# First self attention: queries and keys by 512-column matmuls over four tiles, V projected tile by tile inside the first pass

## Chip, cores and metric

One Trainium2 chip, all 8 of its cores. Every core runs the same program on the whole input up to the stages changed here; the time of a run is the device time of the slowest core, in microseconds. A profile shows one execution, on its slowest core.

## The reference

Four attention layers follow each other on an activation `x` of 4 x 1024 tokens x 320 features (4096 token rows, 32 tiles of 128). The change lies in the first self attention of the second layer (L1). Cut to that:

```
def fq_sym(x, bits=8):
    qmax = 127.0
    delta = max(max(abs(x)), 1e-8) / qmax
    return clip(round(x / delta), -128, qmax) * delta

def fq_zero(x, bits=8):
    delta = max(max(x), 1e-8) / 255.0
    return clip(round(x / delta), 0, 255) * delta

def attention(x, ctx, Wq, Wk, Wv, Wo, bo, heads=20):      # ctx is x here
    q, k, v = fq_sym(x @ Wq), fq_sym(ctx @ Wk), fq_sym(ctx @ Wv)
    scores = einsum('bhnd,bhmd->bhnm', q, k) * 16 ** -0.5
    w = fq_zero(softmax(scores))
    return einsum('bhnm,bhmd->bhnd', w, v) ... @ Wo + bo

x = x + attention(layer_norm(x, ln1_g, ln1_b), same, Wq1, Wk1, Wv1, Wo1, bo1)
```

The step `delta` of q, of k and of v is one number each, from the largest magnitude in the whole tensor. So all of q and k must exist before the first score, and all of v before v can be rounded. The step of the probabilities is one number too, so a first pass over all scores finds each row's maximum and sum, and a second pass computes the rounded probabilities and their product with v.

## The kernel before, in words

The functions are called by `self_attention_1` one after the other; each is one or more blocks in which the five engines run their own instruction lists and wait for each other's semaphores. A block ends when all engines have reached its end.

`project_qkv` (stage s1q, lines 679 to 800). Work goes in 16 groups of two tiles (`QKV_TILES = 2`). VectorE normalises a tile into `xn` (L708); TensorE transposes it into `ps_t`, three 128x128 transposes (`turn`, L734); ScalarE applies gain and shift and writes `xT` (`affine`, L778). The 320 features are three chunks: two of 128 rows and one of 64. The last one is stored twice, on the lower and on the upper 64 partitions, so that two half-height matmuls of different outputs can run beside each other. TensorE then computes seven outputs of a group (`products`): five of the 640 query and key columns, 256 tokens wide (`s1q_ps<-s1q_xT,s1x_wqk`), and two of V, one per tile, 320 columns wide (`s1q_ps<-s1x_wv,s1q_xT`). The whole-height products are L754, the half-height ones L760. They use a ring of six PSUM banks that ScalarE empties into `qk` and `vall` (L786, L789); VectorE takes the largest magnitude of each group (`largest`, L713 and L716). Between the halves of a group the tiles of the next one are turned. SP stores x to DRAM meanwhile.

`qkv_steps` turns these maxima into the steps of q, k and v, with one all-reduce over the partitions on POOL.

`row_maxima` (stage s1m) is the first pass. q and k are rounded in chunks of 128 features: the first by VectorE, the rest by POOL (`round_chunk`, L889 to L902); SP stores each to the DRAM tensor `ints` (L907) and loads them back as stacks per group of four heads (L842). There are 640 rows of scores of 128x1024 (20 groups of 32). For each, TensorE makes two 48-row bf16 matmuls (L946) into one of four PSUM slots, VectorE takes the row maxima (L957), ScalarE the exponentials and their sums (L963), which frees the slot: TensorE waits for the exponential of four rows back. After its last chunk POOL rounds V (L981, L983), fills the stacks that the second pass needs (L989), and SP loads them.

`shift_rows` works out the second pass's constants, `attend` is the second pass; in it POOL copies the V of a head group into `vs` (`gather`, L1153).

The later `f` stage (the feed-forward, L1637 and L1640) and the second layer's attention (`s2a`, L2473 scores and L2515 V) are not touched; rows of theirs are shown further down. L1637 are 128-row products of 512 columns, L1640 half-height ones.

Of the kernel before, what the change touches and what calls it, by code (L numbers as in the profile page):

```python
# [653 lines left out]
class QkvWeights:  # L654
# [3 lines left out]
    def __init__(self, st, A, gname, bname, qname, kname, vname):  # L658
        self.wqk, self.wv = st.sb("wqk", [P, 3, QK]), st.sb("wv", [P, 3, D])
# [15 lines left out]
QKV_GROUPS = NT // QKV_TILES


def project_qkv(nc, st, weights, qk, vall, absmax, x_dram):
# [4 lines left out]
    G, W = QKV_TILES, QKV_TILES * P  # L683
    RING = 6
    OUTS = QKC + G
    HALVES = [range(0, 4), range(4, OUTS)]
    wqk, wv, gain, shift = weights.wqk, weights.wv, weights.gain, weights.shift
    xn, xT = st.sb("xn", [P, G, DP]), st.sb("xT", [P, 2, 3, W])
    ps_t, ps = st.ps("ps_t", [P, 2, 512]), st.ps("ps", [P, RING, 512])
    normed, turned, made, projected, copied, x_stored = (st.sem(n) for n in (  # L690
        "normed", "turned", "made", "projected", "copied", "x_stored"))
    with nc.Block() as block:
# [2011 lines left out]
```

## Time and profile before

| | us |
|---|---|
| median of 3 timed runs | 2809.64 |
| lowest and highest of them | 2807.55, 2833.08 |
| span of the profiled execution, slowest core | 2804.4 |
| spans of the other cores in it | 2785.5 to 2797.7 |
| mean granted TensorE clock of the cores | 0.769 to 0.774 |
| TensorE busy | 2280.0 |
| VectorE busy | 1878.4 |
| ScalarE busy | 1744.4 |
| POOL busy | 414.8 |

The span runs from the first instruction to the last; the timed runs also hold what lies around it. Their median is 5.2 us above this execution's span. Engines are PE (TensorE), PEld (its weight loads), DVE (VectorE), ACT (ScalarE), POOL and SP (the engine that issues the DMAs). A clock of 1.00 is 2.4 GHz, 0.50 is 1.2 GHz.

### The profile page before, as it was taken

The page shows a single profiled execution, that of the slowest core. Times are in us where ns is not written, and L with a number is a line of the kernel's source. Part 1 is how long each engine was busy: PE and PEld are TensorE (multiplying, and loading weights), DVE is VectorE, ACT ScalarE, POOL GpSimd, SP SyncE. Part 2 cuts the span into 40 slices and gives each one's busy share as a digit, 9 for nine tenths or more (in the row PEclk, how much of TensorE's full clock was granted, in tenths as well). Part 3 has the DMA queues.
Part 4 walks back from the last instruction along what each step waited for, and adds up shares of the span by engine and source line. Part 5 has one row for each costly group of instructions (what it writes and reads, how often), then busy time and mean ns, then how long its engine had stood idle before and what let it go on. Part 6 is the DMA issues. An engine that isn't in the chain of part 4 may idle for free. (4 is left out here: it accounts for less than half of the span.)

```text
span 2804.4 us, 26517 instructions; the slowest of 8 cores (2785.5 to 2804.4 us)
## 1 busy us (share of the span) xinstructions
PE 2280.0 (81%) x8556; PEld 869.1 (31%) x8620; DVE 1878.4 (67%) x2694; ACT 1744.4 (62%) x2689; POOL 414.8 (15%) x399
## 2 busy tenths in 40 slices
PE   6998992999999999957799798885439987686797
PEld 3455771111111111111134343343023563112444
DVE  1286333999999999967799797975961113573414
ACT  1222441999999999979999898982932021443302
POOL 1011003211112150000010100002920012001001
PEclk9999996555555555579999999997569956797697
DMA  5012001011011110011111112110150002102000
GB/s 148 17 40 86 28 1 53 28 47 36 22 49 38 45 38 27 34 22 41 37 32 32 47 38 49 36 36 19 56 161 14 0 0 91 38 20 84 26 0 10
DMA packets 61412, 113.91 MB, mean 41 GB/s; under 512 B 10013, under 2 KB 45917, under 8 KB 56253
## 3 DMA queue, kind: packets, MB, share of 16 engines
q1 hardware_dynamic: 61273, 112.21, 13.3%
q8 instruction: 69, 1.13, 0.2%
q14 instruction: 70, 0.57, 0.1%
HBM read 78.14 MB, written 26.12 MB: 37 GB/s over the span
## 5 line engine op out<-in xcount | busy, mean ns | idle before, releaser
L946 PE MATMUL s1m_ps_rows<-s1m_mks,s1m_mqs 48*128 48x512 bf16 x1280 | 658.9, 617 | 114.3 <-DMA s1m_mks<-ints 50.3
L957 DVE TENSOR_REDUCE s1r_ntops<-s1m_ps_rows 128x1 f32<-128x1024 f32 x640 | 724.1, 1205 | 33.8 <-PE s1m_ps_rows L946 33.8
L963 ACT ACTIVATE s1m_ps_rows<-s1m_ps_rows,s1r_ntops 128x1024 f32<-128x1024 f32 x640 | 696.4, 1088 | 39.3 <-DVE s1r_ntops L957 39.3
L1307 ACT ACTIVATE s1a_w<-s1a_ps_keys 128x1024 f32<-128x1024 f32 x640 | 594.2, 1117 | 50.5 <-PE s1a_ps_keys L1218 45.6
L1322 DVE TENSOR_SCALAR s1a_wq<-s1a_w 128x1024 bf16<-128x1024 f32 x640 | 436.1, 706 | 102.2 <-ACT s1a_w L1307 99.8
L1218 PE MATMUL s1a_ps_keys<-s_arena 128*128 128x512 bf16 x1218 | 364.0, 387 | 43.1 <-ACT s1a_w L1307 25.3
L946 PEld LDWEIGHTS s1m_ps_rows<-s1m_mks,s1m_mqs 48*128 48x128 bf16 x1280 | 82.9, 108 | 689.9 <-ACT s1m_ps_rows L963 617.1
L2586 DVE TENSOR_REDUCE s2a_halves<-s2a_ps_m 128x1 f32<-128x512 f32 x160 | 102.3, 685 | 81.5 <-PE s2a_ps_m L2473 80.4
L1232 PE MATMUL s1a_ps_z<-s1a_wq,s1a_vs 128*32 128x512 bf16 x1280 | 128.7, 393 | 32.5 <-DVE s1a_zs L1328 17.3
L1218 PEld LDWEIGHTS s1a_ps_keys<-s_arena 128*128 128x128 bf16 x1280 | 91.6, 98 | 196.7 <-ACT s1a_w L1307 116.1
L963 ACT ACTIVATION_READ_ACCUMULATOR s1m_ps_rows<-s1m_ps_rows,s1r_ntops 128x1 f32 x640 | 123.3, 193 | 0.0
L2553 ACT ACTIVATE s2a_w<-s2a_ps_s 128x1024 f32<-128x1024 f32 x80 | 78.6, 1023 | 70.0 <-PE s2a_ps_s L2492 69.9
L1705 DVE SCALAR_TENSOR_TENSOR f_inner<-f_ps_a,w_b,f_act_g 128x512 f32<-128x512 f32 x30 | 22.5, 751 | 130.0 <-ACT f_act_g L1678 130.0
L1678 ACT ACTIVATE f_act_g<-f_ps_g,w_b 128x512 f32<-128x512 f32 x30 | 20.6, 687 | 120.7 <-PE f_ps_a L1640 120.7
L2208 PE MATMUL k1s_ps_s<-s_arena,k1s_q_int 128*128 128x512 bf16 (+1 forms) x94 | 42.6, 543 | 62.9 <-ACT k1s_q_int L2220 62.9
L778 ACT ACTIVATE s1q_xT<-s1q_ps_t,s1x_shift,s1x_gain 128x128 f32<-128x128 f32 x96 | 36.9, 455 | 88.9 <-PE s1q_ps_t L734 88.9
L889 POOL TENSOR_SCALAR s_arena<-s_arena,s_inv 128x1024 f32<-128x1024 f32 x19 | 21.2, 1117 | 447.2 <-DMA ints<-s1m_stage 437.7
L1232 PEld LDWEIGHTS s1a_ps_z<-s1a_wq,s1a_vs 128*32 128x32 bf16 x1280 | 33.3, 93 | 171.7 <-issue 83.8
L754 PE MATMUL s1q_ps<-s1q_xT,s1x_wqk 128*128 128x256 f32 x320 | 79.7, 397 | 3.0 <-ACT s1q_xT L778 1.7
L2473 PE MATMUL s2a_ps_m<-s2a_ks,s2a_qs 96*128 96x512 bf16 x160 | 64.5, 436 | 21.2 <-DVE s2a_halves L2586 10.7
L364 ACT ACTIVATE s_arena<-s_arena 128x384 f32<-128x384 f32 x32 | 16.8, 524 | 99.5 <-DVE s_arena L392 99.5
L336 PE MATMUL l_ring<-s_arena 128*128 128x384 f32 (+1 forms) x192 | 75.1, 512 | 4.0 <-DMA s_arena<-in_xT_dram 4.0
(296 smaller groups left out, 3073.4 us busy)
## 6 DMA issues: line engine op xcount, KB each, us to landing
s_arena<-ints SPq DMA_DIRECT2D x40, 384.0 KB
ints<-s1m_stage SPq DMA_DIRECT2D x12, 768.0 KB, 16.9
s1m_mqs<-ints SPq DMA_DIRECT2D x20, 384.0 KB
s1m_mks<-ints SPq DMA_DIRECT2D x20, 384.0 KB
s1x_X<-in_x_dram SPq DMA_DIRECT2D x4, 1280.0 KB, 14.9
x<-s1x_X SPq DMA_DIRECT2D x4, 1280.0 KB, 10.2
s_arena<-s1a_zs SPq DMA_DIRECT2D x80, 64.0 KB, 2.8
exps<-k1s_e SPq DMA_DIRECT2D x8, 640.0 KB, 2.9
```

Of the source, the lines that this page charges most:

```text
L336: last = nc.tensor.matmul(ps_s[:, j, 0:W], xT[j][0:kc, c, :], wqk[0:kc, c, ds(n // TB, 1), :], start=c == 0, stop=c == 2)
L754: nc.tensor.matmul(out, left(slice(0, P), c), right(slice(0, P), c), start=c == 0, stop=False)
L946: last = nc.tensor.matmul(ps[:, m % 4, c * 512:(c + 1) * 512], qs[n % 2][:, h, t * P:(t + 1) * P], ks[n % 2][:, h, c * 512:(c + 1) * 512], ...
L957: dve.tensor_reduce(ntops[:, m:m + 1], ps[:, m % 4, :], AX_X, ALU.max, negate=True).then_inc(topped, 1)
L963: act.activation(ps[:, m % 4, :], ps[:, m % 4, :], ACT.Exp, bias=ntops[:, m:m + 1], accum_out=sums[:, m:m + 1]).then_inc(exped, 1)
L1218: last = nc.tensor.matmul(ps_s[:, m % SB, a * 512:(a + 1) * 512], ks[n % 2][:, h, kt * P:(kt + 1) * P], qs[n % 2][:, h, qh * 512:(qh + 1) ...
L1232: last = nc.tensor.matmul(ps_z[32 * h:32 * h + 32, :], vs[:, n % 2, h, kt, :], wq[:, (2 * step + h // 2) % 6, (h % 2) * 512:(h % 2 + 1) * ...
L1307: act.activation(w[:, n % 4, :], ps_s[:, n % SB, :], ACT.Exp).then_inc(exped, 1)
L1322: dve.tensor_scalar(wq[:, n % 6, :], w[:, n % 4, :], MAGIC, MAGIC, ALU.add, ALU.subtract).then_inc(rounded, 1)
L2473: nc.tensor.matmul(ps_m[:, m % 2, :], qs[g % NB][0:nr, h, t * P:(t + 1) * P], ks[g % NB][0:nr, h, half * 512:(half + 1) * 512], start=True ...
L2553: act.activation(w[:, 2 * (kt % 2) + p, :], ps_s[:, p, :], ACT.Exp, scale=float(DH) ** -0.5).then_inc(exped, 1)
L2586: dve.tensor_reduce(halves[:, g % 2].rearrange("p n a -> p (n a)")[:, m:m + 1], ps_m[:, m % 2, :], AX_X, ALU.max).then_inc(h_topped, 1)
```

## The change

The projection makes only queries and keys, in 8 groups of four tiles: an output is 512 columns wide. Five outputs per group, 40 in all, go in pairs: the whole-height products of two outputs with at most one tile's transposes behind each (`turns`), and then the two half-height ones side by side. ScalarE writes the turned tile's two whole chunks into the place where V will stand (`turned_x` is `vall`), and the third into `x3`, from where POOL copies 64x64 quarters into the same place. The turned, scaled x thus stays where it is: row chunk 2 of tile n lies as tokens 0 to 63 on the lower and tokens 64 to 127 on the upper 64 partitions.

V is projected in `row_maxima`, into the same ring of four slots as the rows: 24 tiles before the first row, and one after each of rows 20, 40, ... 160 (`VALUES_AHEAD, VALUES_EVERY = 24, 20`). A tile is two whole-height products of 320 columns and two of 64 rows by 64 tokens each. ScalarE copies the result over the tile's x. VectorE takes the largest magnitude of every four tiles: six times before the first row, twice behind row 449; from there the step of v follows in three small operations, with an all-reduce on POOL between. POOL rounds V once that step is there. `wv` is loaded in the block before. V now lies as tile by column, no longer as head by tile.

```diff
-QKV_TILES = 2
+QK_TILES = 4
+QK_GROUPS = NT // QK_TILES
...
+    def first_pair(s):
+        return QKC * s // 2
+    def turns(j, i):
+        for s in range(QK_GROUPS - 1):
+            n = 2 * (j - first_pair(s)) + i
+            if 0 <= n < G and j < first_pair(s + 1):
+                return G * (s + 1) + n
+        return None
...
+        @block.gpsimd
+        def _(pool):
+            for n in range(NT):
+                s, i = divmod(n, G)
+                pool.wait_ge(made, n + 1)
+                for half in range(2):
+                    rows, cols = slice(64 * half, 64 * half + 64), slice(i * P + 64 * half, i * P + 64 * half + 64)
+                    last = pool.tensor_copy(turned_x[rows, n, 2 * P:D], x3[rows, s % 2, cols])
+                last.then_inc(kept, 1)
...
+            def whole_rows(o):
+                s, k = divmod(o, QKC)
+                if k == 0:
+                    pe.wait_ge(made, G * (s + 1))
+                if o >= RING:
+                    pe.wait_ge(copied, o - RING + 1)
+                for c in range(2):
+                    nc.tensor.matmul(ps[:, o % RING, :], wqk[:, c, k * P:(k + 1) * P], main_rows(turned_x, G * s, G, c),
+                                     start=c == 0, stop=False)
...
-            for s in range(QKV_GROUPS):
-                products(s)
+            for j in range(OUTS // 2):
+                for i in range(2):
+                    whole_rows(2 * j + i)
+                    n = turns(j, i)
+                    if n is not None:
+                        turn(n)
+                for i in range(2):
+                    rest_rows(2 * j + i, i)
...
+VALUES_AHEAD, VALUES_EVERY = 24, 20
+def row_jobs():
+    first = [("value", n) for n in range(VALUES_AHEAD)]
+    for m in range(BH * TB):
+        first.append(("row", m))
+        n, left = divmod(m, VALUES_EVERY)
+        if left == VALUES_EVERY - 1 and VALUES_AHEAD + n < NT:
+            first.append(("value", VALUES_AHEAD + n))
+    return first
...
+            def values(n, q):
+                bank = ps[:, q % RING, 0:D]
+                for c in range(2):
+                    nc.tensor.matmul(bank, vall[:, n, c * P:(c + 1) * P], wv.tile[:, c, :], start=c == 0, stop=False)
+                for half in range(2):
+                    r = slice(64 * half, 64 * half + 64)
+                    last = nc.tensor.matmul(ps[r, q % RING, 0:D], vall[r, n, 2 * P:D], wv.tile[r, 2, :], start=False, stop=True)
+                last.then_inc(v_made, 1)
...
+            pe.wait_ge(wv.loaded, wv.total)
+            for q, (what, n) in enumerate(work):
+                if q >= RING:
+                    before, number = work[q - RING]
+                    pe.wait_ge(v_copied if before == "value" else exped, number + 1)
+                if what == "value":
+                    values(n, q)
+                else:
+                    rows_of(n, q)
...
+            for i in range(ahead_tops):
+                value_tops(i)
             for m in range(T * NG):
                 dve.wait_ge(scored, m + 1)
-                dve.tensor_reduce(ntops[:, m:m + 1], ps[:, m % 4, :], AX_X, ALU.max, negate=True).then_inc(topped, 1)
+                dve.tensor_reduce(ntops[:, m:m + 1], ps[:, place[m] % RING, :], AX_X, ALU.max, negate=True).then_inc(topped, 1)
+                if m == T * (NG - 6):
+                    for i in range(ahead_tops, NT // VT):
+                        value_tops(i)
+                    dve.wait_ge(v_topped, NT // VT)
+                    dve.tensor_reduce(v_most[:], v_tops[:], AX_X, ALU.max).then_inc(v_step, 1)
+                if m == T * (NG - 4):
+                    dve.wait_ge(v_whole, 1)
+                    dve.tensor_scalar(v_delta, v_all[:], 1e-8, 1.0 / QMAX, ALU.max, ALU.mult).then_inc(v_step, 1)
...
+            pool.wait_ge(v_step, 1)
+            pool.partition_all_reduce(v_all[:], v_most[:], P, RMAX).then_inc(v_whole, 1)
+            pool.wait_ge(v_step, 3)
```

TensorE's list in the projection, before, from the start of a group of two tiles:

```order
L754 MATMUL s1q_ps<-s1q_xT,s1x_wqk 128x256 x8
L734 MATMUL s1q_ps_t<-ident,s1q_xn 128x128 x3
L760 MATMUL s1q_ps<-s1q_xT,s1x_wqk 128x256 x4
L754 MATMUL s1q_ps<-s1q_xT,s1x_wqk 128x256 x2
L754 MATMUL s1q_ps<-s1x_wv,s1q_xT 128x320 x4
L734 MATMUL s1q_ps_t<-ident,s1q_xn 128x128 x3
L760 MATMUL s1q_ps<-s1q_xT,s1x_wqk 128x256
L760 MATMUL s1q_ps<-s1x_wv,s1q_xT 128x320 x2
```

And now, two rounds of two outputs, the second output of the first round being the first of a group:

```order
L761 MATMUL s1q_ps_t<-ident,s1q_xn 128x128 [waits s1q_made,s1q_normed]
L761 MATMUL s1q_ps_t<-ident,s1q_xn 128x128 x2
L772 MATMUL s1q_ps<-s_arena,s1x_wqk 128x512 [waits s1q_made]
L772 MATMUL s1q_ps<-s_arena,s1x_wqk 128x512
L761 MATMUL s1q_ps_t<-ident,s1q_xn 128x128 [waits s1q_made,s1q_normed]
L761 MATMUL s1q_ps_t<-ident,s1q_xn 128x128 x2
L778 MATMUL s1q_ps<-s1q_x,s1x_wqk 128x512 x2
L772 MATMUL s1q_ps<-s_arena,s1x_wqk 128x512 [waits s1q_copied]
L772 MATMUL s1q_ps<-s_arena,s1x_wqk 128x512
L761 MATMUL s1q_ps_t<-ident,s1q_xn 128x128 [waits s1q_made,s1q_normed]
L761 MATMUL s1q_ps_t<-ident,s1q_xn 128x128 x2
```

The V products are gone from here, the products of queries and keys are twice as wide and half as many, and the moving side is the arena in which V will stand.

TensorE's list in the row stage: the end of the 24 V tiles and the first rows, then the first V tile among the rows (`s1m_wv` are V's weights, `s1m_mqs` and `s1m_mks` the stacks of q and k):

```order
L998 MATMUL s1m_ps_rows<-s1m_wv,s_arena 128x320 [waits s1m_m_v_copied]
L998 MATMUL s1m_ps_rows<-s1m_wv,s_arena 128x320
L1001 MATMUL s1m_ps_rows<-s1m_wv,s_arena 64x320 x2
L1010 MATMUL s1m_ps_rows<-s1m_mks,s1m_mqs 128x512 [waits s1m_m_loaded0,s1m_m_v_copied]
L1010 MATMUL s1m_ps_rows<-s1m_mks,s1m_mqs 128x512
...
L1010 MATMUL s1m_ps_rows<-s1m_mks,s1m_mqs 128x512 [waits s1m_m_exped]
L1010 MATMUL s1m_ps_rows<-s1m_mks,s1m_mqs 128x512
L998 MATMUL s1m_ps_rows<-s1m_wv,s_arena 128x320 [waits s1m_m_exped]
L998 MATMUL s1m_ps_rows<-s1m_wv,s_arena 128x320
L1001 MATMUL s1m_ps_rows<-s1m_wv,s_arena 64x320 x2
L1010 MATMUL s1m_ps_rows<-s1m_mks,s1m_mqs 128x512 [waits s1m_m_exped]
```

Before, the list of this stage began with the first row of scores, and held nothing but rows.

## Rows read from the trace of the kernel before

**Rows 1.** The page: the TensorE clock granted, 40 slices of 70 us, in tenths.

```profile
PEclk9999996555555555579999999997569956797697
```

**Rows 2.** Busy time by stretch: projection, row stage. Columns: from:to, us, engines, PEclk, DMA.

```profile
276.00:430.00 154.00, 152.75 (x748) 112.98 (x746) 51.94 (x86) 66.53 (x200) 0.00 (x0) 1.00 0.07 23
480.00:1190.00 710.00, 646.57 (x1256) 81.40 (x1256) 708.36 (x627) 707.10 (x1251) 131.16 (x104) 0.50 0.11 37
```

**Rows 3.** Timeline of PE in the projection. Columns: start us, us long, what.

```profile
331.99 3.72 PE L754 MATMUL s1q_ps<-s1q_xT,s1x_wqk 128*128 128x256 f32 x16
335.55 0.49 PE L734 MATMUL s1q_ps_t<-ident,s1q_xn 128*128 128x128 f32 x3
335.97 1.13 PE L760 MATMUL s1q_ps<-s1q_xT,s1x_wqk 64*128 64x256 f32 x8
...
338.00 2.32 PE L754 MATMUL s1q_ps<-s1x_wv,s1q_xT 128*128 128x320 f32 x8
340.15 0.49 PE L734 MATMUL s1q_ps_t<-ident,s1q_xn 128*128 128x128 f32 x3
```

**Rows 4.** Timeline of all engines at the projection's two ends.

```profile
268.24 2.20 ACT L778 ACTIVATE s1q_xT<-s1q_ps_t,s1x_shift,s1x_gain 128x128 f32<-128x128 f32 x6 [2.48 <-PE s1q_ps_t L734]
270.50 5.81 PE L754 MATMUL s1q_ps<-s1q_xT,s1x_wqk 128*128 128x256 f32 x16 [1.72 <-ACT s1q_xT L778]
...
429.41 0.85 PE L760 MATMUL s1q_ps<-s1x_wv,s1q_xT 64*128 64x320 f32 x3
...
430.84 1.49 DVE L713 TENSOR_REDUCE s_absmax<-s_arena 128x5 f32<-128x1280 f32 x1 [6.61 <-ACT s_arena L789]
432.24 0.81 DVE L716 TENSOR_REDUCE s_absmax<-s_arena 128x1 f32<-128x640 f32 x1
434.42 0.25 DVE L812 TENSOR_REDUCE s1m_most<-s_absmax 128x6 f32<-128x96 f32 x1 [1.37 <-PEq L107]
```

**Rows 5.** Timeline of all engines at the row stage's start.

```profile
442.33 0.75 DVE L889 TENSOR_SCALAR s_arena<-s_arena,s_inv 128x1024 f32<-128x1024 f32 x1 [0.31 <-PEq L809]
...
480.58 29.50 PE L946 MATMUL s1m_ps_rows<-s1m_mks,s1m_mqs 48*128 48x512 bf16 x54 [50.31 <-DMA s1m_mks<-ints]
```

**Rows 6.** Timelines of DVE over the row stage, of ACT and PEld inside it.

```profile
481.64 724.08 DVE L957 TENSOR_REDUCE s1r_ntops<-s1m_ps_rows 128x1 f32<-128x1024 f32 x640 [33.79 <-PE s1m_ps_rows L946]
...
640.14 1.09 ACT L963 ACTIVATE s1m_ps_rows<-s1m_ps_rows,s1r_ntops 128x1024 f32<-128x1024 f32 x1
...
640.26 0.13 PEld L946 LDWEIGHTS s1m_ps_rows<-s1m_mks,s1m_mqs 48*128 48x128 bf16 x2 [1.00 <-ACT s1m_ps_rows L963]
```

**Rows 7.** Timeline of PE in the later feed-forward, full clock.

```profile
2141.51 0.69 PE L1640 MATMUL f_ps_g<-f_hT,w_w 64*128 64x512 f32 x1
2141.52 0.69 PE L1640 MATMUL f_ps_a<-f_hT,w_w 64*128 64x512 f32 x1
...
2146.20 0.69 PE L1640 MATMUL f_ps_g<-f_hT,w_w 64*128 64x512 f32 x1
...
2147.26 0.55 PE L1627 MATMUL f_ps_t<-ident,f_xn 128*128 128x128 f32 x3
```

**Rows 8.** Busy time by stretch, as rows 2: the clock rising, and half when idle.

```profile
274.00:275.00 1.00, 1.00 (x4) 0.81 (x3) 0.00 (x0) 0.00 (x0) 0.00 (x0) 0.62 1.03 338
...
440.00:445.00 5.00, 0.00 (x0) 0.00 (x0) 3.75 (x14) 1.28 (x1) 0.38 (x1) 0.50 0.00 0
```

**Rows 9.** Timeline of PE in the second layer's attention.

```profile
2376.58 0.80 PE L2515 MATMUL s2a_ps_z<-w_wv,s_xT 64*128 64x320 f32 x2
...
2380.28 0.39 PE L2473 MATMUL s2a_ps_m<-s2a_ks,s2a_qs 96*128 96x512 bf16 x1 [0.21 <-DVE s2a_halves L2586]
```

**Rows 10.** Busy time by stretch, as rows 2, in the same place.

```profile
2380.00:2382.00 2.00, 1.58 (x4) 0.30 (x3) 1.90 (x4) 0.00 (x0) 0.00 (x0) 0.70 0.19 68
```

**Rows 11.** Timeline of POOL late in the row stage.

```profile
1006.10 0.80 POOL L981 TENSOR_SCALAR s1m_spare<-s_arena,s_small 128x640 f32<-128x640 f32 x1 [0.20 <-POOL s1m_stage L892]
...
1033.40 13.87 POOL L989 MEMSET s_arena<- 128x4096 bf16 x4
```

More of the change, by code:

```diff
@@ L761, in _, with rest_rows @@
+            def rest_rows(o, half):
+                s, k = divmod(o, QKC)
+                r = slice(64 * half, 64 * half + 64)
+                nc.tensor.matmul(ps[:, o % RING, :], wqk[r, 2, k * P:(k + 1) * P], x3[r, s % 2, :], start=False,
+                                 stop=True).then_inc(projected, 1)
             pe.wait_ge(weights.loaded, weights.total)
@@ L791, in _ @@
             for i in range(G):
                 affine(i)
-            for s in range(QKV_GROUPS):
-                for h, outs in enumerate(HALVES):
-                    if s + 1 < QKV_GROUPS:
-                        affine(G * (s + 1) + h)
-                    for k in outs:
-                        copy(s, k)
-def qkv_steps(nc, st, absmax, small, inv, mult):
-    most, three, all_three = st.sb("most", [P, QKC + 1]), st.sb("three", [P, 3]), st.sb("all_three", [P, 3])
-    delta, inverse = small[:, 8:11], small[:, 11:14]
+            for j in range(OUTS // 2):
+                for i in range(2):
+                    n = turns(j, i)
+                    if n is not None:
+                        affine(n)
+                for i in range(2):
+                    copy(2 * j + i)
@@ L807, in qkv_steps, with qk_steps @@
+def qk_steps(nc, st, absmax, small, inv, mult, wv):
+    most, two, all_two = st.sb("most", [P, QKC]), st.sb("two", [P, 2]), st.sb("all_two", [P, 2])
+    delta, inverse = small[:, 8:10], small[:, 11:13]
     step, whole = st.sem("step"), st.sem("whole")
@@ L809, in qkv_steps, with _ @@
     with nc.Block() as block:
+        @block.sync
+        def _(sp):
+            load_rows_twice(sp, wv.tile, wv.dram, wv.loaded)
         @block.vector
@@ L831, in _, with __init__ @@
         def _(pool):
-            pool.wait_ge(step, 6)
-            pool.partition_all_reduce(all_three[:], three[:], P, RMAX).then_inc(whole, 1)
+            pool.wait_ge(step, 5)
+            pool.partition_all_reduce(all_two[:], two[:], P, RMAX).then_inc(whole, 1)
+class ValueWeights:
+    total = 48
+    def __init__(self, st, dram):
+        self.tile, self.dram, self.loaded = st.sb("wv", [P, 3, D]), dram, st.sem("wv_loaded")
 def load_stack(sp, stack, first, parts, g, loaded):
@@ L876, in row_maxima @@
     v_scaled = spare[:, 0:H * TB * DH // VP]
-    ps = st.ps("ps_rows", [P, 4, S])
+    RING, VT = 4, 4
+    ps = st.ps("ps_rows", [P, RING, S])
+    v_tops, v_most, v_all = st.sb("v_tops", [P, NT // VT]), st.sb("v_most", [P, 1]), st.sb("v_all", [P, 1])
+    v_delta, vinv = small[:, 10:11], small[:, 13:14]
+    v_made, v_copied, v_topped, v_step, v_whole = (st.sem("m_" + s) for s in (
+        "v_made", "v_copied", "v_topped", "v_step", "v_whole"))
+    work = row_jobs()
+    place = {n: i for i, (what, n) in enumerate(work) if what == "row"}
     loaded = [st.sem(f"m_loaded{j}") for j in range(2)]
```

166 lines of the change are left out of this document (75 added, 91 removed).

## The prediction

> **What bounds the kernel now.** I read the page first: TensorE's granted clock is full in some stages and half in others [rows 1], so the two stages that the change touches must be read apart. Then the busy time in each of the two, then TensorE's timeline in each, and from there what VectorE and ScalarE do at the seams.
>
> In the projection (s1q) TensorE works without a gap: 152.75 of 154 us, at full clock, while ScalarE is busy 67 us and VectorE 52 us [rows 2]. Its timeline is one pattern per two tiles: eight 256-column products in 3.56 us, three transposes in 0.42, four half-height products (two at a time, one in each half of the rows) and two more of 256 columns in 2.03, four 320-column V products in 2.15, transposes again, three more half-height ones [rows 3]. 3.56 / 8 is 0.445 us for 256 columns; 2.15 / 4 is 0.54 for 320. From the first product at 270.50 to the end of the last at 429.41 + 0.85 = 430.26 are 160 us [rows 4], nearly all of it streamed columns.
>
> Then TensorE stands still for 50.31 us until the first stacks have landed (480.58), although its engine block begins about 442.3, where VectorE's first rounding stands [rows 5]. From 481.64 VectorE takes 640 row maxima in 724.08 us without one gap, 1.131 us each. ScalarE's exponential takes 1.09 us, and every pair of score matmuls waits for the exponential that frees its bank (its weight load waits 1.00 us for ScalarE) [rows 6]. How much room is in that ring of four: a row needs 1.06 us from its matmuls' start to VectorE's (480.58 to 481.64 [rows 5, 6]), so the row loaded at 640.26 is scored at 641.3. The exponential at 640.14 is the next row's but three, so this row's comes three pitches later, at 643.53, and VectorE begins on it a little over one pitch before that, at 642.3. TensorE can be late by 1.0 us; everything beyond that is lost, since neither VectorE nor ScalarE has a gap in which to catch up.
>
> **The change, part by part.**
>
> *Projection without V, 512 columns.* The feed-forward later in the program already runs this pattern: four 128x512 f32 products, then a pair on two halves of the rows. One such round takes 2146.20 - 2141.51 = 4.69 us [rows 7]. The new stage has 40 outputs, 20 rounds: 93.8 us. Its other 28 transposed tiles stand between whole-height products; I price them by the old place, 0.42, a little less for the seam they no longer cross: 0.40 each, 11.2 us. The start is later: four tiles must be turned and scaled before the first product, not two, and ScalarE needs about 1.1 us a tile (2.20 for two [rows 4]), so 272.6 instead of 270.50. The clock is half until about 274.4 [rows 8], 3.9 us after the first product; I keep that 3.9 us, which costs 1.95. TensorE's end: 272.6 + 1.95 + 105.0 = 379.6 instead of 430.3. The tail grows: the last two outputs end together, two copies of 512 columns (about 0.6 each, estimated from 1.09 for an exponential over 1024 [rows 6]) and one maximum over 2560 elements follow; that maximum is 1.49 us for 1280 and 0.81 for 640 [rows 4], so 2.85. Tail 4.15 against 433.05 - 430.26 = 2.8. The small reduction that goes saves 0.15. Term: **-49.5 us**, bounds -44 (4.9 a round, the pace with a transition at every turn) and -54 (4.5 a round, from 0.427 us of streaming per 256 columns and nothing more at the turns than 0.36). The POOL copies (64 of 64x64) and the ScalarE copies hide: ScalarE has about 1.2 for two copies and 1.4 x 1.1 for the scaling, under 3 us of work, per round of 5.3. A turn waits for a tile that was scaled one round earlier, and POOL's copies only for ScalarE, so I expect no stall there.
>
> *24 V tiles before the first row.* They start at 442.4 as wv, issued by SP about 8 us earlier, has landed (same size as other weights; nothing else is on that queue). A tile is two whole-height products of 320 columns (2 x 0.54), and a pair on quadrants. No row shows quadrants (64 rows, 64 columns). As a pair on two halves of the rows it costs 0.53 plus 0.3 of transitions: a pair at 512 columns takes 2147.26 - 2146.20 = 1.06, 0.2 over streaming, and the product before it 0.1 more [rows 7]. So 1.91 us; one after the other it would be 2.44, and with half the transitions 1.75. The clock is half in the stand-still [rows 8] and rises after 3.9 us, as in s1q: 24 x 1.91 + 1.95 = 47.8, end at 490.2. The last copy (0.5, estimated as above) and the last maximum over four tiles (1.49) stand before VectorE's first row: 492.3 instead of 481.64. The stand-still hides 39 of the 50 us; the rest is the term: **+10.7 us**, bounds +6 (1.75 and a short seam) and +23 (2.44). The exponential's table load, now behind the copies, hides under VectorE's last V maximum and first row.
>
> *Eight V tiles among rows 20 to 160.* Here I need the clock. In the row stage it is half although TensorE is busy for 646.57 of 710 us [rows 2]. After the V tiles ahead it will be full; does it stay? In the second attention it was full while 320-column f32 products stood between the 96-row bf16 scores, and fell some 3 to 5 us after the last f32 product (2376.58; mean 0.70 from 2380 to 2382), though the gaps between scores were 0.2 us [rows 9, 10]. The rows here have 48 rows, so I take half. A 320-column product then takes twice 0.54; a tile 0.37 (weights behind the wait) + 2.15 + 1.07 + 0.3 of transitions, less the 0.13 that the next row's weights now hide: 3.7 us. Less 1.0 of room: 2.7 lost per tile, times 8: **+21.6 us**. Bounds: +5 (full clock: tile 2.15, rows at full clock too, so 0.65 lost each) and +30 (no room at all in the ring: 3.7 x 8). The ScalarE copy of the tile falls into the stall, and costs nothing.
>
> The Trainium skill ("TensorE: Matmul & The Clock Gate", section "Why this matters for your kernels") says that the clock is lost by an idle gap between bursts. In the row stage there would be none after the V tiles, so by that rule the term would be about 5 us and not 21.6. The rows of the second attention speak against it here; it stands below as a rival.
>
> *VectorE's V maxima.* The six ahead are in the term above. The two left (2 x 1.45) and the small reduction (0.25 [rows 4]) stand in the gapless run of row maxima, and two small ones of the same size later: **+3.7 us**, bounds +2.7 (if the ring's room takes 1.0) and +5. The wait for the all-reduce at row 512 should cost nothing: POOL has rounded its last chunk by 1006.1 [rows 11], about row 463, and row 512 is 55 us later. V's rounding (27 us, 1006.10 to 1033.40) and the fills (13.87) then start at row 512, and end some 100 us before the rows do. In the second pass POOL's gather reads with a stride; it is filled a group ahead, so nothing.
>
> **Sum.** -49.5 + 10.7 + 21.6 + 3.7 = -13.5 us against the profiled span of 2804.4: 2790.9. The timed runs' median, 2809.64, is 5.2 above that span; I keep that difference: **2796 us**, -0.5%. A measurement of this kernel can tell about 1% from no change (below 2781.5 or above 2837.7).
>
> **Rivals.**
> 1. *The clock stays full once V has raised it.* Then the eight tiles cost 5: 2796 - 16.6 = 2779.5, just over 1% faster. For it: the rule above, and no idle gap. Against it: rows 9 and 10, where the same kind of change brought it down with gaps of 0.2 us.
> 2. *The quadrant pair does not overlap* (slower than before). In the two matmuls with 64 rows and 64 columns the second waits for the first: 0.53 more for each of 24 tiles, 1.07 for each of 8: 12.7 + 8.6 = 21.3, so 2817, 0.3% slower. It decides from 0.35 us more per tile at full clock. For it: no row of before shows such a pair. Against: pairs on two halves of the rows start 0.01 us apart [rows 7]. The Trainium skill ("TensorE: Matmul & The Clock Gate", "Part 3: Packing small matmuls — row/col tiling") says that row and column tiling compose.
> 3. *The clock does not rise over the V tiles ahead*, as a third of a tile's time is half or quarter array: 24 x 3.7 = 89 us, 40 more: 2837, 1% slower. For it: a clock of half at a busy TensorE exists [rows 2]. Against: s1q's mix is like it, and rises [rows 8].
> 4. *The row pattern gives more room than I found* or the projection runs at its lower bound: terms of -54, +6, +18, +3: 2782.
>
> **Chances.** My forecast with its near variants (2786 to 2806) 0.58; rival 1 0.12; rival 2 0.12; rival 3 0.04; rival 4 0.10; something unseen 0.04. Range 2776 to 2817. Faster by over 1%: rival 1 and a corner of 4: 0.15; slower by over 1%: most of rival 3 and unseen: 0.04; within 1%: 0.81.
>
> **What would show it.** First product about 272.6 and VectorE's last projection maximum about 383.5, a round of five products with 1.6 turned tiles 5.3 us. V tiles at 1.9 us after 4 us at twice that; VectorE's first row 50 us after its first rounding (39 now). Eight stalls of 2.7 us before the maxima of rows 20, 40 ... 160, granted clock 0.5 there. From VectorE's first row to its last 749 us instead of 724. I am wrong if that stretch is below 735, if the quadrant pair's starts lie 0.2 us or more apart, or if the projection shows TensorE waiting.

## The result, and the profile after

The changed kernel takes 2799.05 us (median of 15 runs, 2794.22 to 2833.48); in the same comparison the kernel before takes 2809.5. The ratio is 0.9962, 95% interval 0.995 to 0.9974: 0.4% faster, which is within 1% of no change. The forecast was 2796, range 2776 to 2817. The profiled execution has a span of 2793.5 us on its slowest core, number 7, whose rows stand below (the rows of before are of core 0, whose first transposed tile is at 267.26; here it is at 267.05). In one experiment, e1, the cores of one die were disturbed in the profiled execution, and its rows are read from a core of the other.

The page: the granted clock, as in [rows 1]. Slices are 70 us; the seventh and eighth (420 to 560) hold the seam and the first rows.

```profile
PEclk9999986555555555579999999997579956797697
```

The sixth slice (350 to 420) is down from 9 to 8: it holds the stand-still behind the projection, which lay in the seventh before. The V tiles ahead of the rows run at full clock but for the first two (0.93 in the mean from 390 to 440), and the row stage still runs at half.

TensorE's timeline in the projection, its start and its last two rounds, which answer to [rows 3] and [rows 4] (columns: start us, us long, what, idle before it and who ended that):

```profile
272.56 3.78 PE L772 MATMUL s1q_ps<-s_arena,s1x_wqk 128*128 128x512 f32 x4 [1.25 <-ACT s1q_x L805]
...
368.80 3.70 PE L772 MATMUL s1q_ps<-s_arena,s1x_wqk 128*128 128x512 f32 x8
...
373.49 3.70 PE L772 MATMUL s1q_ps<-s_arena,s1x_wqk 128*128 128x512 f32 x8
377.12 1.13 PE L778 MATMUL s1q_ps<-s1q_x,s1x_wqk 64*128 64x512 f32 x4
392.24 2.47 PE L998 MATMUL s1m_ps_rows<-s1m_wv,s_arena 128*128 128x320 f32 x4 [14.00 <-PEq L832]
...
395.90 2.03 PE L998 MATMUL s1m_ps_rows<-s1m_wv,s_arena 128*128 128x320 f32 x4
```

The first product is at 272.56. A round of two outputs without turned tiles takes 373.49 - 368.80 = 4.69 us, and the products end at 377.12 + 1.13 = 378.25. No product after the start waits. Then TensorE stands still for 14 us, and the V tiles begin. The first takes 395.90 - 392.24 = 3.66 us, the second is still slow in part, then they settle.

The end of the 24 V tiles, the first rows and the first V tile among them, in TensorE's timeline (the 50.31 us of stand-still in [rows 5] were here):

```profile
437.75 1.34 PE L998 MATMUL s1m_ps_rows<-s1m_wv,s_arena 128*128 128x320 f32 x4
...
439.71 1.34 PE L998 MATMUL s1m_ps_rows<-s1m_wv,s_arena 128*128 128x320 f32 x4
440.99 0.76 PE L1001 MATMUL s1m_ps_rows<-s1m_wv,s_arena 64*64 64x320 f32 x4
441.68 1.90 PE L1010 MATMUL s1m_ps_rows<-s1m_mks,s1m_mqs 48*128 48x512 bf16 x8
446.18 17.99 PE L1010 MATMUL s1m_ps_rows<-s1m_mks,s1m_mqs 48*128 48x512 bf16 x32 [2.60 <-ACT s1m_ps_rows L1060]
464.26 2.50 PE L998 MATMUL s1m_ps_rows<-s1m_wv,s_arena 128*128 128x320 f32 x4
466.70 1.33 PE L1001 MATMUL s1m_ps_rows<-s1m_wv,s_arena 64*64 64x320 f32 x4
467.96 4.62 PE L1010 MATMUL s1m_ps_rows<-s1m_mks,s1m_mqs 48*128 48x512 bf16 x10
```

A tile ahead of the rows takes 439.71 - 437.75 = 1.96 us (the left-out row is that tile's second half). Its four matmuls of 64 rows by 64 columns (a 320-column product appears as two records) take 441.68 - 440.99 = 0.69 together, where the forecast had 0.53 + 0.2 for one pair of half-height products of this length: the quadrants run side by side. Among the rows, at half clock, a tile takes 467.96 - 464.26 = 3.70 us.

VectorE's timeline, which answers to [rows 6]: its first rounding, the last V maximum ahead, and all row maxima.

```profile
392.25 0.75 DVE L946 TENSOR_SCALAR s_arena<-s_arena,s_inv 128x1024 f32<-128x1024 f32 x1 [0.30 <-PEq L832]
...
442.26 1.49 DVE L1033 TENSOR_REDUCE s1m_v_tops<-s_arena 128x1 f32<-128x1280 f32 x1 [6.35 <-ACT s_arena L1057]
443.66 22.70 DVE L1039 TENSOR_REDUCE s1r_ntops<-s1m_ps_rows 128x1 f32<-128x1024 f32 x20
469.03 22.71 DVE L1039 TENSOR_REDUCE s1r_ntops<-s1m_ps_rows 128x1 f32<-128x1024 f32 x20 [2.67 <-PE s1m_ps_rows L1010]
493.79 22.71 DVE L1039 TENSOR_REDUCE s1r_ntops<-s1m_ps_rows 128x1 f32<-128x1024 f32 x20 [2.05 <-PE s1m_ps_rows L1010]
519.17 22.71 DVE L1039 TENSOR_REDUCE s1r_ntops<-s1m_ps_rows 128x1 f32<-128x1024 f32 x20 [2.67 <-PE s1m_ps_rows L1010]
544.41 22.71 DVE L1039 TENSOR_REDUCE s1r_ntops<-s1m_ps_rows 128x1 f32<-128x1024 f32 x20 [2.53 <-PE s1m_ps_rows L1010]
569.03 22.71 DVE L1039 TENSOR_REDUCE s1r_ntops<-s1m_ps_rows 128x1 f32<-128x1024 f32 x20 [1.91 <-PE s1m_ps_rows L1010]
594.41 22.71 DVE L1039 TENSOR_REDUCE s1r_ntops<-s1m_ps_rows 128x1 f32<-128x1024 f32 x20 [2.67 <-PE s1m_ps_rows L1010]
619.57 22.71 DVE L1039 TENSOR_REDUCE s1r_ntops<-s1m_ps_rows 128x1 f32<-128x1024 f32 x20 [2.46 <-PE s1m_ps_rows L1010]
644.16 327.01 DVE L1039 TENSOR_REDUCE s1r_ntops<-s1m_ps_rows 128x1 f32<-128x1024 f32 x289 [1.88 <-PE s1m_ps_rows L1010]
971.10 2.85 DVE L1033 TENSOR_REDUCE s1m_v_tops<-s_arena 128x1 f32<-128x1280 f32 x2
...
974.06 72.47 DVE L1039 TENSOR_REDUCE s1r_ntops<-s1m_ps_rows 128x1 f32<-128x1024 f32 x64
...
1046.70 143.72 DVE L1039 TENSOR_REDUCE s1r_ntops<-s1m_ps_rows 128x1 f32<-128x1024 f32 x127
```

The first rounding is 442.33 - 392.25 = 50.1 us earlier than in [rows 5]. Between it and the first row maximum lie 51.4 us where before there were 39.3. Eight waits for TensorE, 18.84 us in all, stand ahead of rows 20, 40 ... 160. The V maxima take 974.06 - 971.10 = 2.96. From the first row to the end of the last are 1190.42 - 443.66 = 746.8 us, against 724.1 in [rows 6].

### The profile page after: what moved, and what is told of

Same layout as the page of the kernel before. It is cut to its first block and busy times, and to the rows that moved or that the text cites. A ratio compares the mean times of both kernels' runs of the same rounds, so it can differ in the third digit from the quotient of the medians.

```text
span 2793.5 us, 26239 instructions; the slowest of 8 cores (2764.0 to 2793.5 us)
## 1 busy us (share of the span) xinstructions
PE 2303.9 (82%) x8444; PEld 834.0 (30%) x8444; DVE 1876.0 (67%) x2680; ACT 1746.5 (63%) x2649; POOL 428.6 (15%) x464
## 3 DMA queue, kind: packets, MB, share of 16 engines
q1 hardware_dynamic: 61273, 112.21, 13.5%
## 5 line engine op out<-in xcount | busy, mean ns | idle before, releaser
L1039 DVE TENSOR_REDUCE s1r_ntops<-s1m_ps_rows 128x1 f32<-128x1024 f32 x640 | 724.9, 1206 | 18.8 <-PE s1m_ps_rows L1010 18.8
L1010 PE MATMUL s1m_ps_rows<-s1m_mks,s1m_mqs 48*128 48x512 bf16 x1280 | 644.6, 608 | 72.5 <-ACT s1m_ps_rows L1060 13.4
L1318 PE MATMUL s1a_ps_keys<-s_arena 128*128 128x512 bf16 x1280 | 377.7, 387 | 32.6 <-ACT s1a_w L1407 23.1
L1806 DVE SCALAR_TENSOR_TENSOR f_inner<-f_ps_a,w_b,f_act_g 128x512 f32<-128x512 f32 x30 | 22.5, 751 | 130.7 <-ACT f_act_g L1779 130.7
L772 PE MATMUL s1q_ps<-s_arena,s1x_wqk 128*128 128x512 f32 x160 | 78.7, 621 | 1.3 <-ACT s1q_x L805 1.3
L1352 PE MATMUL s1a_ps_o<-s1a_wo,s_arena 128*128 128x320 f32 x144 | 51.7, 471 | 31.1 <-DMA s_arena<-s1a_zs 19.3
```

The lines of the kernel that those rows point to most:

```text
L772: nc.tensor.matmul(ps[:, o % RING, :], wqk[:, c, k * P:(k + 1) * P], main_rows(turned_x, G * s, G, c), start=c == 0, stop=False)
L1010: last = nc.tensor.matmul(ps[:, q % RING, c * 512:(c + 1) * 512], qs[n % 2][:, h, t * P:(t + 1) * P], ks[n % 2][:, h, c * 512:(c + 1) * 51 ...
L1039: dve.tensor_reduce(ntops[:, m:m + 1], ps[:, place[m] % RING, :], AX_X, ALU.max, negate=True).then_inc(topped, 1)
L1318: last = nc.tensor.matmul(ps_s[:, m % SB, a * 512:(a + 1) * 512], ks[n % 2][:, h, kt * P:(kt + 1) * P], qs[n % 2][:, h, qh * 512:(qh + 1) ...
```

## The experiments

Five cut into the part with the costs (the V tiles), three into the projection, and one was the changed kernel again. For all of them but e1 this table gives four stretches, each the median over the eight cores of the profiled execution: when the first projection tile is turned; from there to the first row maximum; from the first to the last row maximum; from there to the last exponential of the second pass. It is worked out from the timelines.

```
kernel              starts  to first row  rows    second pass
before              266.4   213.5         722.9   665.5
after               267.3   176.9         745.7   665.3
after, again        267.4   176.9         746.1   665.9
e2 all ahead        267.8   192.8         723.2   667.8
e3 sixteen ahead    267.1   164.0         769.3   665.9
e5 short V in rows  266.1   177.0         739.6   667.6
e6 early V          267.8   179.0         723.2   668.4
e4 before, no V     277.4   176.4         722.9   665.5
e7 fill on POOL     274.1   177.0         722.9   665.0
e8 halves 2 and 3   275.5   170.2         722.9   666.0
```

Before and after differ by -36.6 up to the first row and by +22.8 over the rows: -13.8, and by no more than 0.2 to 0.4 in the second pass. The intervals of the ratios below are 12 to 24 us wide, so the terms are read from these stretches, and the totals can only be set beside them.

### e1: no V tile among the rows

The eight tiles among the rows are left out; those eight tiles of V are not projected in this kernel. VectorE still takes all eight V maxima, the last two over what lies in the arena.

```diff
-        if left == VALUES_EVERY - 1 and VALUES_AHEAD + n < NT:
-            first.append(("value", VALUES_AHEAD + n))
```

> The changed kernel without the eight V tiles among the rows (their V stays unprojected, so this part of the output is not computed). Theory (each tile makes VectorE wait for what TensorE needs for it beyond the ring's room): the eight waits, 18.8 us together in the changed kernel's trace, vanish; from VectorE's first row maximum to its last 728 us instead of 746.8, of which 3 are V maxima; time 2799 - 19 = 2780, ratio to the kernel before 0.9895. Rival (part of these waits would be spent anyway, for stacks or for POOL, or the second pass gives it back): 10 us or less gained, ratio 0.993 or more.

Measured: 2778.34 us, ratio 0.9874 (0.9846 to 0.9903). VectorE's timeline on core 6, row stage:

```profile
444.37 255.75 DVE L1037 TENSOR_REDUCE s1r_ntops<-s1m_ps_rows 128x1 f32<-128x1024 f32 x226
```

All waits have gone with the tiles. The view ends at 700 us, behind the last of the eight places, and its 226 maxima follow each other without a gap, where after has eight; from the first row to the end of the last are 727.3 us on this core (forecast 728) against 746.8 in after. The ratio is 0.0088 below that of after, 25 us by the ratios, with intervals of some 8 us; the waits are 18.8.

### e2: all 32 V tiles ahead, and e3: only 16

```diff
-VALUES_AHEAD, VALUES_EVERY = 24, 20
+VALUES_AHEAD, VALUES_EVERY = 32, 20
```

> All 32 V tiles before the first row. Theory: a tile ahead costs 1.96 us once the stacks have landed, one among the rows 2.35 on average; so the first row maximum comes 8 x 1.96 = 15.7 us later (67 us after VectorE's first rounding instead of 51.4), the 18.8 of waits go, and two V maxima leave the gapless run (-2.9): -6 us, 2793, ratio 0.994. Rival (tiles among the rows are nearly free, the 18.8 are only moved): 10 us slower than the changed kernel, ratio 0.9997.

(e3 has 16 in the same place.)

> 16 V tiles ahead, 16 among the rows. Theory: V ahead ends before the stacks land, so the first row maximum comes as in the kernel before, about 39.3 us after VectorE's first rounding (-12); eight more waits of 2.35 (+18.8), two more V maxima in the run (+2.9): +9.6 us, 2808.5, ratio 0.9997; 16 waits of 37.7 us in all. Rival (the stand-still before the first row is what costs, tiles among the rows are cheap): faster than the changed kernel, ratio 0.993 or less.

Measured: e2 2788.2 us, 0.9903 (0.9865 to 0.9942); e3 2808.79 us, 0.9978 (0.9957 to 0.9999). Both intervals hold the forecast ratios (0.994 and 0.9997), e2's only just: it gives 16 to 38 us, the table's stretches 16.7. In e2 the first row is 192.8 - 176.9 = 15.9 us later, eight times 1.96 and a little, and the rows take 723.2 with no wait, 22.5 less. In e3 the first row is 12.9 us earlier and not 15.7: it waits for more than V. The timeline of all engines in e3:

```profile
431.75 2.72 PE L1010 MATMUL s1m_ps_rows<-s1m_mks,s1m_mqs 48*128 48x512 bf16 x6 [4.77 <-DMA s1m_mks<-ints]
...
432.79 2.36 DVE L1039 TENSOR_REDUCE s1r_ntops<-s1m_ps_rows 128x1 f32<-128x1024 f32 x2 [3.81 <-PE s1m_ps_rows L1010]
```

VectorE's 3.81 us ahead of the first row are no V tile: TensorE itself has waited 4.77 us for the first stacks to land. Its sixteen waits among the rows are 38.9 us in the median of the cores (forecast 37.7). Up to the moment at which the stacks land a tile ahead costs nothing, beyond it 1.96 us; a tile among the rows costs a wait of 1.9 to 2.7 and its share of VectorE's maxima. The 8 tiles that after has among its rows cost 22.8 us there, and 15.9 ahead.

### e5: a shorter V tile among the rows

In the eight tiles one of the two whole-height products is left out, so these eight are projected from a part of the width.

```diff
-                for c in range(2):
+                for c in range(2 if n < VALUES_AHEAD else 1):
```

> The changed kernel with one of the two whole-height V products left out in the eight tiles among the rows (they hold only part of the sum). Theory (wait = length of the tile on TensorE less the room of 1.0): at half clock the tile is 1.07 us shorter, 2.6 instead of 3.7, so each wait is 1.6 where it was 2.67, and none gains from a clock that rises within the tile: 8 x 1.6 = 12.8 us instead of 18.8; time 2793, ratio 0.994. Rival (an interruption of the rows has a fixed price, refilling the ring): waits stay at 18 to 19 us, no change.

Measured: 2793.45 us, 0.9922 (0.9898 to 0.9945). VectorE's timeline, the first of eight waits (the others are 1.59 and 1.60):

```profile
446.89 22.70 DVE L1039 TENSOR_REDUCE s1r_ntops<-s1m_ps_rows 128x1 f32<-128x1024 f32 x20
471.19 22.72 DVE L1039 TENSOR_REDUCE s1r_ntops<-s1m_ps_rows 128x1 f32<-128x1024 f32 x20 [1.60 <-PE s1m_ps_rows L1010]
```

TensorE's timeline at the same place:

```profile
467.49 1.44 PE L998 MATMUL s1m_ps_rows<-s1m_wv,s_arena 128*128 128x320 f32 x2
...
470.12 5.32 PE L1010 MATMUL s1m_ps_rows<-s1m_mks,s1m_mqs 48*128 48x512 bf16 x11
```

The tile takes 470.12 - 467.49 = 2.63 us instead of 3.70, 1.07 less, and the wait falls from 2.67 to 1.60 by all of it. At both lengths the wait is the tile's length less the same constant, 3.70 - 2.67 = 2.63 - 1.60 = 1.03, the room in the ring of four banks. The granted clock stays at 0.50 from 450 to 660: behind none of the shorter tiles does it rise.

### e4, e7, e8: where the projection's gain comes from

These are made from the kernel before. V's projection is left out and V is filled with ones, so that the rest of the stage stays as it was: two tiles a group, 256 columns. e4 fills on VectorE, e7 on POOL, and e8 is e7 with the outputs of a group split 2 and 3 instead of 4 and 1 around the second turned tile. 

```diff
-    OUTS = QKC + G
+    OUTS = QKC
...
+            dve.memset(vall, 1.0)
```

> The kernel before with V's projection left out (V is filled with ones; queries and keys still by 256 columns, two tiles a group). It tells what the wider matmuls give by themselves. Theory (they give little, since the products stream at 1.04 of their columns already): a group of two tiles takes 3.56 + 0.42 + 1.06 + 0.97 + 0.42 + about 0.6 = 7.0 us instead of 9.9, so VectorE's first rounding comes 46 us earlier than in the kernel before (at about 396, with the changed kernel at 392.2: width is worth 4 us), the row stage is unchanged (39.3 us from there to the first row maximum), time 2809.5 - 46 = 2763, ratio 0.9835. Rival (width itself is worth 10 us or more): first rounding at 402 or later, ratio 0.9855 or more.

Measured: 2785.0 us, 0.9919 (0.9877 to 0.9961): a miss. TensorE's timeline of one group, and VectorE's at the start:

```profile
386.07 3.72 PE L753 MATMUL s1q_ps<-s1q_xT,s1x_wqk 128*128 128x256 f32 x16 [0.62 <-ACT s1q_xT L777]
...
392.08 0.49 PE L733 MATMUL s1q_ps_t<-ident,s1q_xn 128*128 128x128 f32 x3
392.50 0.70 PE L759 MATMUL s1q_ps<-s1q_xT,s1x_wqk 64*128 64x256 f32 x2
393.82 3.72 PE L753 MATMUL s1q_ps<-s1q_xT,s1x_wqk 128*128 128x256 f32 x16 [0.62 <-ACT s1q_xT L777]
```

```profile
270.77 8.59 DVE L716 MEMSET s_arena<- 128x10240 f32 x1 [2.09 <-issue]
```

Two things came in that I had not counted. The fill holds the stage back by 11 us (277.4 against 266.4 in the table), which is the experiment's own doing. And a group takes 393.82 - 386.07 = 7.75 us, 0.75 more than I had expected: with V gone, nothing stands between the last turned tile and the product that needs it, and TensorE waits for ScalarE's scaling. That wait is what e7 and e8 ask about.

> e4_before_no_v again (the kernel before without V's projection), with V filled with ones by POOL instead of VectorE: in e4 that fill stood ahead of the first normalised tile and took 8.59 us and 2 more of idle time. Theory: the projection then starts as in the kernel before; its groups take 7.75 us as in e4 (9.9 before), so from the first transpose to VectorE's first rounding 139.3 us as in e4, against 175.1 before and 125.2 changed: V's leaving gives 35.8 us and four tiles with 512 columns another 14.1. Time 2809.5 - 35.8 = 2773.7, ratio 0.987 (e4: 0.9919). Rival (the fill was not what delayed e4): ratio stays near 0.992.

> e7 with one number changed: the first tile of the next group is turned behind two outputs instead of four, and the second behind the other three, ahead of three half-height products instead of one. Theory (the two-tile groups without V lose 0.6 us each because TensorE waits for ScalarE to scale the tile that was turned last; the four-tile groups have no such wait): the wait shrinks or goes, a group takes 7.2 us instead of 7.75, 16 groups 9 us less; ratio 0.984. Rival (the group's length is the products' own, width is what saves): 7.7 us a group, ratio 0.987.

```diff
-    HALVES = [range(0, 4), range(4, OUTS)]
+    HALVES = [range(0, 2), range(2, OUTS)]
```

Measured: e7 2781.95 us, 0.9917 (0.9887 to 0.9946); e8 2782.64 us, 0.9915 (0.9878 to 0.9951). Both times miss (forecast were ratios of 0.987 and 0.984), and e7's ratio is the one that its rival named, that the fill was not what had delayed e4. The table says otherwise: the fill on POOL delays the start too, by 7.7 us where that on VectorE cost 11. In e7, POOL's timeline and VectorE's:

```profile
264.21 8.63 POOL L726 MEMSET s_arena<- 128x10240 f32 x1 [5.45 <-POOLq L443]
```

```profile
264.29 9.53 DVE L708 TENSOR_SCALAR s1q_xn<-s1x_X,meanvar,rstd 128x320 f32<-128x320 f32 x4
```

VectorE's first four operations, with which it normalises two tiles, take 9.53 us together and end 1 us after the fill does; in the kernel before they take 1.25 (at 266.45). The Trainium skill ("SBUF — State Buffer", section "Who interferes with whom") says that VectorE and GpSimd share a port pair, as an exclusive lock. This trace agrees with it: the first of the four takes 8.73 us (from 264.29), so it begins with the fill and ends 0.2 us behind it, and the other three follow.

So the totals of e4, e7 and e8 say little, and the stretch from the first turned tile says what was asked. TensorE's timeline in e8:

```profile
290.20 1.99 PE L756 MATMUL s1q_ps<-s1q_xT,s1x_wqk 128*128 128x256 f32 x8 [0.19 <-ACT s1q_xT L780]
...
296.20 1.13 PE L762 MATMUL s1q_ps<-s1q_xT,s1x_wqk 64*128 64x256 f32 x6
297.51 1.99 PE L756 MATMUL s1q_ps<-s1q_xT,s1x_wqk 128*128 128x256 f32 x8 [0.19 <-ACT s1q_xT L780]
```

A group is 297.51 - 290.20 = 7.31 us, the wait 0.19 instead of 0.62, and the first row comes 177.0 - 170.2 = 6.8 us sooner. In all it takes off 16 x (7.75 - 7.31) = 7.0 us. With that the projection's gain splits up. e3 shows it whole, since there the stacks and not V set the first row, as before: 213.5 - 164.0 = 49.5. Without V, at two tiles, it is 213.5 - 177.0 = 36.5. The other 13 are the four tiles and 512 columns, and about half of them is the wait that a two-tile group without V would have, and that another split also nearly takes away. The rest, some 6 us, I put down to fewer changes between kinds of product; no run separates that.

### e6: V tiles where TensorE stood still

All 32 tiles go ahead. wv is loaded during the projection; two tiles follow its last product, four go into the 14 us in which the scales are worked out, and 26 come ahead of the first row.

```diff
+EARLY_IN_PROJECTION, EARLY = 2, 6
...
+            pe.wait_ge(wv.loaded, wv.total)
+            pe.wait_ge(kept, EARLY_IN_PROJECTION)
+            for n in range(EARLY_IN_PROJECTION):
+                pe.wait_ge(copied, OUTS + n - RING + 1)
+                value_tile(nc, ps[:, (OUTS + n) % RING, 0:D], turned_x, n, wv).then_inc(projected, 1)
...
+        @block.tensor
+        def _(pe):
+            for n in range(EARLY_IN_PROJECTION, EARLY):
+                value_tile(nc, ps[:, (n - EARLY_IN_PROJECTION) % 4, 0:D], vall, n, wv).then_inc(v_made, 1)
...
-VALUES_AHEAD, VALUES_EVERY = 24, 20
+VALUES_AHEAD, VALUES_EVERY = 32, 20
...
-    first = [("value", n) for n in range(VALUES_AHEAD)]
+    first = [("value", n) for n in range(EARLY, VALUES_AHEAD)]
```

> All 32 V tiles ahead of the first row, six of them in TensorE's idle time: wv is loaded during the projection, two tiles follow the projection's last product, four stand in the block of the quantisation steps. Theory (TensorE's own work before the first row is what delays it, and the clock stays full because TensorE is busy up to the seams): the projection's end moves by 0.5 us at most, the steps' block not at all, 26 x 1.96 = 51 us in the row block without a slow start; first row maximum 2 us later than in the changed kernel, no waits among the rows (-18.8), two V maxima fewer in the run (-2.9): -19.5 us, 2779.5, ratio 0.9895. Rival (the clock falls at the seams, as the block ends are idle for more than a microsecond): 2 to 4 us more, ratio 0.991.

Measured: 2774.94 us, 0.989 (0.9848 to 0.9931), 1.1% faster than before and the fastest kernel here that computes everything. TensorE's timeline at the seam, then busy time by stretch, as [rows 2], then VectorE's first row:

```profile
375.86 1.13 PE L791 MATMUL s1q_ps<-s1q_x,s1x_wqk 64*128 64x512 f32 x4
...
383.14 1.31 PE L693 MATMUL s1m_ps_rows<-s1v_wv,s_arena 128*128 128x320 f32 x4 [2.23 <-PEq L107]
...
391.81 1.31 PE L693 MATMUL s1m_ps_rows<-s1v_wv,s_arena 128*128 128x320 f32 x4 [0.79 <-PEq L853]
```

```profile
376.00:396.00 20.00, 16.97 (x69) 7.43 (x70) 8.85 (x21) 4.33 (x10) 0.37 (x1) 1.00 0.00 0
```

```profile
444.74 255.74 DVE L1058 TENSOR_REDUCE s1v_ntops<-s1m_ps_rows 128x1 f32<-128x1024 f32 x226
```

The idle of 14.00 us is down to 2.23 and 0.79, the clock stays full across both (1.00), and all 32 tiles are done in about the time in which after does 24: the first row after 179.0 us, the rows in 723.2. Together 902.2 against 922.6, 20.4 us less. In e2, which has all 32 ahead but none early, the two are 916.0: 6.6 us of the 20.4 come from leaving the rows, 13.8 from the idle time, which is six tiles of 1.96 and the slow start.

### The changed kernel again

> The changed kernel itself, on the same chip as the two above, so that their ratios can be set against it: 0.9962 of the kernel before, as measured; waits among the rows 18.8 us in eight.

Measured: 2795.94 us, 0.9955 (0.9926 to 0.9984). Its stretches are those of after to 0.6 us, its waits among the rows 18.8 us on core 7 and 19.3 in the median of the cores.

## Why the prediction was right, and where it was off

*The projection, -49.5.* From the first turned tile to VectorE's first rounding are 175.3 us before and 125.5 after, in the median of the eight cores: **-49.8**. A round is 4.69 and the first product at 272.56, as forecast; TensorE ends at 378.25, 1.35 earlier than forecast: a turned tile costs 0.33 and not 0.40 (a round with two of them 306.60 - 301.25 = 5.35, less 4.69), 2 us in all, while the clock comes up later than I took it to. Half until 274.4 was a misreading of [rows 8] (0.62 in the mean from 274 to 275 is half until 274.76), and in after it is half until 277.9 (0.56 from 277 to 278), which costs 0.7 more than the 1.95. VectorE's maximum ends at 379.39 + 2.82 = 382.21 instead of 383.5. The forecast had not split this term into V's leaving and the wider groups, and where I split it later, for e4, I was wrong by three quarters of a microsecond a group, because I left out who waits for ScalarE once V's products no longer stand in between.

*24 tiles ahead, +10.7.* From the first rounding to the first row maximum, again in the median of the cores, are 38.1 us before and 51.45 after: **+13.4**, a quarter more than forecast. The end came at 51.4 on core 7, where the forecast had 492.3 - 442.33 = 50. The tile was 1.96 and not 1.91, which is 24 x 0.05 = 1.2, and the slower pace at the start cost 441.68 - 392.24 - 24 x 1.96 = 2.4 instead of 1.95. The other 1.2 us is in before: I had read its 39.3 on core 0, where it is longest, and the cores lie between 36.1 and 39.3, since the stacks land at different moments; after, where V sets the time, they lie between 51.1 and 51.7. The stand-still hid the rest; e2 shows that each further tile costs its full length.

*Eight tiles among the rows, +21.6.* Measured 18.84 (18.5 to 19.7 over the cores). The mechanism was right in its parts: half clock, 3.70 us a tile, 1.03 of room (e5), waits at rows 20 to 160, and none without the tiles (e1). The size is off where the granted clock rises behind the tile. Busy time by stretch, columns as in [rows 2]: behind the first four rows; behind the first tile, where it doesn't; around the second, where it does within the tile; behind the fourth, where it does a little later.

```profile
444.00:446.00 2.00, 0.00 (x0) 0.00 (x0) 2.00 (x3) 1.09 (x2) 0.00 (x0) 0.78 0.14 40
```

```profile
468.00:470.00 2.00, 2.00 (x7) 0.66 (x6) 0.97 (x1) 0.44 (x1) 0.00 (x0) 0.50 0.00 0
```

```profile
490.00:493.00 3.00, 3.00 (x8) 1.11 (x7) 1.74 (x2) 2.98 (x6) 0.00 (x0) 0.52 0.19 74
493.00:494.00 1.00, 1.00 (x6) 0.39 (x5) 0.21 (x1) 0.44 (x1) 0.00 (x0) 1.00 0.19 80
...
495.00:496.00 1.00, 0.05 (x1) 0.00 (x0) 1.00 (x2) 0.95 (x1) 0.00 (x0) 1.00 0.06 23
496.00:497.00 1.00, 0.69 (x2) 0.12 (x2) 1.00 (x2) 1.00 (x3) 0.30 (x1) 0.66 0.01 2
```

```profile
544.00:546.00 2.00, 1.67 (x8) 0.50 (x6) 1.59 (x2) 0.36 (x2) 0.00 (x0) 0.97 0.00 0
```

TensorE's timeline behind the second tile:

```profile
493.15 1.90 PE L1010 MATMUL s1m_ps_rows<-s1m_mks,s1m_mqs 48*128 48x512 bf16 x8
496.31 4.00 PE L1010 MATMUL s1m_ps_rows<-s1m_mks,s1m_mqs 48*128 48x512 bf16 x7 [1.26 <-ACT s1m_ps_rows L1060]
```

The three waits of 2.67 are those with the clock at half throughout; the three of 1.88 to 2.05 have it full from within the tile; the two of 2.46 and 2.53 from the first score matmuls behind it. At full clock a pair of score matmuls takes 0.47 us instead of 0.92 (four in 1.90 at 493.15, five in 4.62 at 467.96), so the row that VectorE waits for is there sooner. Then the ring is full, TensorE stands still for 1.26 us (495.05 to 496.31), and the clock falls again. Which of the eight tiles get the clock does not depend on the tile alone: on the other cores it rises at four to six of them, and not always at the same.

*VectorE's V maxima, +3.7.* Measured 2.96, small reduction included, and about 0.2 for the two small ones before 1046.70 (974.06 + 72.47 = 1046.53). The all-reduce at row 512 costs nothing, as forecast. About 0.08 us more for each of the eight waits (22.71 for 20 maxima instead of 22.63) was not in the forecast. The last two terms together are the table's +22.8, forecast 25.3. The sum: -49.8 + 13.4 + 22.8 = **-13.6** against -13.5. That it comes out so close is partly luck: 2.7 us too little ahead of the rows and 2.5 too much among them cancel. The timed runs differ by less, 2809.5 - 2799.05 = 10.5 us (by the interval 7 to 14), and 2799 stands 3 us above the 2796 of the forecast: in the median of the cores after loses 0.9 us before the projection and 2.4 behind the second pass, where the change touches nothing. The cores of one execution end up to 30 us apart (2764.0 to 2793.5), so the totals do not tell 3 us.

*The rivals.* Rival 1, the clock stays full, has fallen: the row stage shows half. Its premise was also not met. I had written that there would be no idle gap after the V tiles, and there is one of 2.60 us (446.18), since TensorE fills four banks at full clock and then waits for the first exponential. The Trainium skill ("TensorE: Matmul & The Clock Gate", section "Why this matters for your kernels") lays the loss of the clock to an idle gap. The trace agrees in that the fall comes inside the gap, where the granted clock is 0.78 from 444 to 446. But the gap's length alone does not decide. In e6 the clock stays at 1.00 over 2.23 us of idle between f32 products, and behind the second tile among the rows it is down again after 1.26 us (0.66 from 496 to 497, then 0.50). The work ahead of the gap differs, f32 products in the one case and score matmuls in the other, and in [rows 9, 10] the clock fell over scores with gaps of 0.2 us. No run changes the kind of work and holds the gap, so the share of each stays open. Rival 2 has fallen: the quadrants overlap, four in 0.69 us. Rival 3 has fallen: two tiles at a slower pace, then 1.96. Rival 4 is partly so: the projection ended 1.35 us sooner than I said, the ring had the room that I said.

## What to carry to other kernels

Work moved out of a full stage into a stand-still is free only up to the moment at which the stand-still's own cause ends, here the stacks; past it, and still more inside a ring without slack, it costs its length less the ring's room, and half the clock nearly doubles that length (1.96 and 3.70). When a stage is lightened, look for who was hidden behind what is gone: here ScalarE's scaling behind V's products. Look for idle time on the path further ahead, too: the 14 us behind the projection took six V tiles, with the first row 2.1 us later than in after, and e6, which uses them, is 34.2 us ahead of the kernel before at the last row, where the change is 13.8.

## What the runs showed of the hardware that was not expected

- The clock rises for a few microseconds inside the row stage, behind five of the eight V tiles (granted 1.00 from 493 to 496, 0.97 from 544 to 546, core 7), and not behind the other three (0.50 from 468 to 470), which are the same instructions; with tiles of 2.63 us instead of 3.70 (e5) it rises at none.
- It stays full over an idle of 2.23 us when f32 products stand on both sides (e6, 376 to 396: 1.00), and falls within one of 2.60 us behind eight score matmuls (0.78 from 444 to 446), and with one of 1.26 us behind eight others (0.66 from 496 to 497).
- While POOL fills 128x10240 elements (8.63 us), a normalisation that VectorE began with it does not end before the fill does: it takes 8.73 us. VectorE takes as long for the same fill (8.59).
